# The last token chunk of Z moves from ScalarE to GpSimd, one product per pair of n

**Profiler page.** How to read it: one execution, slowest core, us unless ns; L and a number is a source line. 1 busy time by engine, 2 the same in 40 slices (tenths; PEclk the granted TensorE clock), 3 DMA queues, 4 the chain that set the end, 5 groups by cost and what they waited for, 6 DMA issues and landing times.

```text
span 515.3 us, 6513 instructions
## 1 busy us (share of the span) xinstructions
PE 430.3 (83%) x2021; PEld 256.1 (50%) x2021; DVE 299.1 (58%) x600; ACT 335.4 (65%) x736; POOL 254.3 (49%) x230
## 2 busy tenths in 40 slices
PE   5988988878889869889978689887886888999992
PEld 3433443344435434444534345444484576887881
DVE  0302473368473458856557997869569267553465
ACT  4245697795777696568699649795186298543242
POOL 2010064369456759657467956885554144332012
PEclk9999998989999979999988788979698799999997
DMA  6102400005200001401000413780210000000003
GB/s 223 41 0 83 125 32 31 20 0 128 80 22 26 16 21 31 116 20 37 25 21 2 110 55 103 227 303 23 107 58 1 2 0 1 0 3 1 1 34 129
DMA packets 18710, 29.11 MB, mean 56 GB/s; under 512 B 2698, under 2 KB 10676, under 8 KB 18420
## 3 DMA queue, kind: packets, MB, share of 16 engines
q1 hardware_dynamic: 18676, 28.70, 18.0%
HBM read 22.27 MB, written 2.23 MB: 48 GB/s over the span
## 4 chain that ended last, share of the span: by engine, by line
PE 47%; ACT 23%; DVE 8%; issue 7%; POOL 2%; ACTq 0%; POOLq 0%; DVEq 0%
ACT loop_buf L1022 10%; PE bank L535 9%; PE bank L670 7%; PE bank L551 7%; ACT front_a L1032 5%; PE bank L616 3%; PE bank L846 3%; PE bank L822 3%; PE bank L573 2%; ACT state L1056 2%; DVE state L1184 2%; PE bank L638 1%; PE bank L620 1%; PE bank L854 1%; PE bank L582 1%
## 5 line engine op out<-in xcount | busy, mean ns | idle before, releaser
L1184 DVE TENSOR_TENSOR_SCAN state<-front_a,bank 128x512 f32<-128x512 f32 x88 | 103.9, 1209 | 63.0 <-PE bank L535 37.9
L535 PE MATMUL bank<-ident,loop_buf 128*128 128x128 f32 x512 | 92.7, 302 | 37.4 <-ACT loop_buf L1022 36.9
L535 PEld LDWEIGHTS bank<-ident,loop_buf 128*128 128x128 f32 x512 | 64.4, 151 | 111.3 <-ACT loop_buf L1022 45.8
L1022 ACT ACTIVATE loop_buf<-copy,b_rows 128x256 f32<-128x256 f32 x252 | 105.2, 495 | 0.1
L1032 ACT ACTIVATE front_a<-loop_buf,a_neg 128x512 f32<-128x512 f32 x128 | 84.5, 711 | 6.3 <-DVE state L1184 3.3
L1560 POOL TENSOR_TENSOR state<-state,front_a 128x1024 f32<-128x1024 f32 x22 | 53.7, 2450 | 31.2 <-DVE state L1184 31.0
L1560 POOL TENSOR_TENSOR state<-state,c_own 128x1024 f32<-128x1024 f32 x22 | 51.8, 2358 | 31.0 <-DVE state L1184 31.0
L1184 DVE TENSOR_TENSOR_SCAN copy<-front_a,bank 128x512 f32<-128x512 f32 x40 | 47.6, 1212 | 33.2 <-PE bank L535 20.4
L551 PE MATMUL bank<-front_c,conv_raw 128*128 128x512 f32 x128 | 60.9, 608 | 2.2 <-ACT front_c L897 0.9
L670 PE MATMUL bank<-state,fold 128*64 128x512 f32 x176 | 55.0, 705 | 0.0
L551 PEld LDWEIGHTS bank<-front_c,conv_raw 128*128 128x128 f32 x128 | 23.2, 197 | 23.1 <-issue 21.3
(11 more groups left out here) (202 smaller groups left out, 730.3 us busy)
## 6 DMA issues: line engine op xcount, KB each, us to landing
front_a<-c_stage SPq DMA_DIRECT2D x32, 128.0 KB, 2.9
c_own<-c_stage SPq DMA_DIRECT2D x32, 128.0 KB, 3.0
loop_buf<-front_b SPq DMA_DIRECT2D x32, 128.0 KB, 2.3
copy<-in_L_attn_x SPq DMA_DIRECT2D x4, 512.0 KB, 3.8
front_b<-in_L_ffn_wo SPq DMA_DIRECT2D x1, 2048.0 KB, 10.3
copy<-in_L_ffn_wq SPq DMA_DIRECT2D x1, 2048.0 KB, 8.3
out<-loop_buf SPq DMA_DIRECT2D x3, 512.0 KB, 2.9
conv_raw<-in_L_attn_conv_w SPq DMA_DIRECT2D x2, 512.0 KB, 3.8
```

The lines of the kernel that those rows point to most:

```text
L535: return pe.transpose(dst, src, ident[:])
L1022: act.activation(zed[:, g % NZ, c, :, i, :], du_rows[b % 2][:, c, :].rearrange("p (k d) -> p k d", k=2 * KD), ACT.Copy, scale=b_rows[:, b ...
L1184: dve.tensor_tensor_scan(state[t % NH][:, j, :], decay[:, u % NDA, :], bank[BU_BANK[u % NBU]][:], 0.0, ALU.mult, ALU.add).then_inc(scanned, 1)
```

**Timings so far.**

| | before |
|---|---|
| time, median of 3 runs | 518.41 us (515.31 to 520.69) |
| profiled execution | 517.08 us |
| span of its profile | 515.3 us |
| busy: PE (TensorE) | 430.3 us, 83% |
| busy: ACT (ScalarE) | 335.4 us, 65% |
| busy: DVE (VectorE) | 299.1 us, 58% |
| busy: POOL (GpSimd) | 254.3 us, 49% |
| Z on ScalarE (L1022), 252 products of 256 columns | 105.2 us, 495 ns each |
| decays on ScalarE (L1032), 128 of 512 columns | 84.5 us, 711 ns each |
| chain that ended last | PE 47%, ACT 23% (L1022 10%, L1032 5%), DVE 8%, POOL 2% |

**Task.**

```python
u = silu(xs)
A = -jnp.exp(A_log)
dbc = u @ W_x
delta = softplus(dbc[..., :dtr] @ W_dt + b_dt)
Bm = dbc[..., dtr:dtr + n]
Cm = dbc[..., dtr + n:]
deltaA = jnp.exp(einsum('bld,dn->lbdn', delta, A))
deltaBu = einsum('bld,bln->lbdn', delta * u, Bm)
def step(h, inp):
    dA, dBu, c = inp
    h = dA * h + dBu
    return (h, einsum('bdn,bn->bd', h, c))
```

**Modification.** GpSimd makes the last chunk (c = 3) of every pair from the second on, in one product of 512 columns, and ScalarE makes the other three. GpSimd does it after the weighing of step t - 1: pair 1 in step 0, and pair t // 2 + 2 in each odd step t. ScalarE made the same chunk in its odd step t for pair t // 2 + 1. The first pair is made as before, by ScalarE and VectorE.

```diff
         def z_count(g, c):
-            return 2 * (c + 1) if g == 0 else C + 2 * C * (g - 1) + 2 * (c + 1)
+            return 2 * (c + 1) if g == 0 else C + 2 * (C - 1) * (g - 1) + 2 * (c + 1)
...
# TensorE, turn_bu
                         if g == 0 and c >= C // 2:
                             pe.wait_ge(z_dve, 2 * (c - C // 2 + 1))
+                        elif c == C - 1:
+                            pe.wait_ge(z_pool, g)
                         else:
                             pe.wait_ge(z_act, z_count(g, c))
...
# ScalarE
             for t in range(B * NST):
-                if t % 2 and t < T_LAST:
-                    make_z(t // 2 + 1, C - 1)
                 for u in range(2 * t + 2, min(2 * t + 4, NU)):
                     make_decay(u)
...
# GpSimd
+            def make_z(g):
+                b, m, c = g // NPAIR, g % NPAIR, C - 1
+                wait_drained(pool, ("du1", b))
+                wait_drained(pool, ("cr", b))
+                if g >= NZ:
+                    pool.wait_ge(bu_filled, 4 * (g - NZ + 1))
+                shape = [P, 2 * KD, 2, P // 2]
+                rows = du_rows[b % 2][:, c, :].rearrange("p (k d) -> p k d", k=2 * KD).unsqueeze(2).to_broadcast(shape)
+                cols = b_rows[:, b % 2, c, 2 * m:2 * m + 2].unsqueeze(1).unsqueeze(3).to_broadcast(shape)
+                pool.tensor_tensor(zed[:, g % NZ, c], rows, cols, ALU.mult).then_inc(z_pool, 1)
...
             for t in range(B * NST):
                 if t >= 1:
                     weigh(t - 1)
+                if t == 0:
+                    make_z(1)
+                elif t % 2 and t // 2 + 2 < B * NPAIR:
+                    make_z(t // 2 + 2)
                 for b, piece in tails(t):
                     tail(b, piece)
                 for b, piece in fronts(t):
                     front(b, piece)
```

More of the change, by code:

```diff
@@ L391, in block_kernel @@
         z_dve = sem("z_dve")
+        z_pool = sem("z_pool")
         bu_filled = sem("bu_filled")
```

**Effect.** Change in run time: -4.3%.

| | before | after |
|---|---|---|
| time, median of 4 runs each | 517.12 us (515.31 to 520.69) | 495.56 us (493.67 to 495.87) |
| ratio, 95% interval | | 0.957 (0.9524 to 0.9616) |
| profiled execution, its span | 517.08, 515.3 us | 495.50, 493.8 us |
| busy PE | 430.3 us | 415.6 us |
| busy ACT | 335.4 us | 310.8 us |

The kernel became 21.6 us faster, twice the forecast 11 us and 1.4 us under the forecast range. In the profiled pair TensorE's last sum of weighed states starts at 348.6 us where it was 370.2, and what follows takes as long as before (145.2 against 145.1 us). ScalarE's first Z product is 2.1 us earlier too (55.1 against 57.2 us); that part lies ahead of the stage that was changed, so the loop stage itself gave 19.5 us in this pair.

The account below looks back on a forecast made before the run. The prediction took TensorE as nearest its limit in the loop stage, most often held up by ScalarE. 17 us gained less 6 lost, about 11 us, gave 507 us, range 497 to 516.

Parts of the forecast that it names:

- The wait for the last chunk: Loop stage: TensorE no longer waits for ScalarE's last-chunk products behind front pieces in about half of 31 pairs; 15 to 20 us gained.
- The price on GpSimd: Near each batch's softplus pieces, the new product uses up GpSimd's 1.9 us slack; 3 to 9 us lost over three batches.
- The idle time that the prediction set against the products: GpSimd idles 59.4 us on scans before its weighings, so 37 us of new products fit in most pairs.
- ScalarE's relief: Loop stage: 62 of ScalarE's 252 Z products leave it, at 0.40 us each on the chain, some 25 us.
- ScalarE's decays also come to the front once Z is shorter: ScalarE in the loop stage: listed after the GpSimd loss, against the gain, with no size given.
- The way to the slower side: TensorE waits for GpSimd's queue through whole batches, 1.2 us in most of 31 pairs; about 525 us; chance of slower 0.07.

**Why the prediction was right in direction and wrong in size.**

The forecast was 507 us (497 to 516): 17 us gained where TensorE waits for the last chunk of Z, less 6 us lost on GpSimd. The measured gain was 21.6 us (517.12 to 495.56 us, ratio 0.957).

**The main cause.** The last chunk of Z stood in ScalarE's queue, and the change removed two things at once: a product that TensorE waited for, and 26.3 us of ScalarE's busy time. Each was worth about half. With ScalarE still making its two products per pair into space that nobody reads, the kernel gained 2.0% (514.92 to 504.37 us); the remaining 2.3%, some 11.7 us by the ratios and 8.8 us by the plain times, came only when ScalarE no longer made them.

**The wait for the last chunk: right.** The prediction read from the chain that ScalarE served a front piece first and the last products after it, with TensorE stopped, and took 15 to 20 us for this. The run with ScalarE's work kept carries GpSimd's load as well; if the two simply add up, its 10.4 us net plus the 4.3 to 6.5 us of that load are 15 to 17 us. Only reordering ScalarE's products ahead of that step's front pieces, with no work moved and nothing new on GpSimd, gave 1.7%, about 9 us. The traces go the same way: TensorE's transposes waited 36.9 us for Z on ScalarE before and 22.8 us with the last products kept but not waited for, 14.1 us less.

**The price on GpSimd: right in size, its place not found.** Forecast were 3 to 9 us, 6 in the sum. Leaving out 30 of the 31 products took the ratio from 0.957 to 0.9486, 4.3 us; adding the same products to the kernel before, unused, took it to 1.0126, 6.5 us. Each figure has an uncertainty of several us, but both lie in the range. The idle time that the prediction set against the products, 59.4 us in which GpSimd waits for scans, holds one wait of 24.8 us ahead of the first weighing, so 34.6 us of it was left for 33.6 us of products. The place was forecast as the weighings that TensorE's sums need. The trace after shows TensorE waiting 0.8 us for one weighing, but 0.7 us with GpSimd's products left out. A longer wait of another kind stands at the turn to the last batch (timeline: start, us, engine, line, operation):

```profile
263.83 2.36 POOL L1548 TENSOR_TENSOR front_b<-front_b 128x1024 f32<-128x1024 f32 x1
...
266.32 2.34 POOL L1553 TENSOR_TENSOR copy<-front_b,copy 128x1024 f32<-128x1024 f32 x1
268.62 2.36 POOL L1561 TENSOR_TENSOR state<-state,front_a 128x1024 f32<-128x1024 f32 x1
268.81 1.94 PE L536 MATMUL bank<-ident,copy 128*128 128x128 f32 x8 [2.95 <-POOL copy L1553]
...
270.93 2.36 POOL L1561 TENSOR_TENSOR state<-state,c_own 128x1024 f32<-128x1024 f32 x1
...
273.24 1.05 POOL L1574 TENSOR_TENSOR loop_buf<-copy,b_rows 128x512 f32<-128x512 f32 x1
```

GpSimd works here without a gap, and TensorE waits 2.95 us for the product of delta and u that the next batch's Z is made from. The kernel before waited 0.8 us in all for that product. Still this isn't the price of the new products, for with 30 of the 31 left out the same wait is there:

```profile
260.89 2.34 POOL L1553 TENSOR_TENSOR copy<-front_b,copy 128x1024 f32<-128x1024 f32 x1
...
263.37 1.06 PE L536 MATMUL bank<-ident,copy 128*128 128x128 f32 x8 [3.14 <-POOL copy L1553]
```

So neither wait shows where the price is paid. What does differ in that trace is that the scans waited 25.6 us for the transposes where it is 34.4 us with the products; why wasn't settled. GpSimd also stood 4.4 us before one of its products, at the turn to the second batch, until ScalarE had copied that batch's rows; whether this cost time on the path isn't shown.

**The step that failed.** The prediction put ScalarE's relief at some 25 us of work, but counted it only where TensorE waited for the last chunk, 17 us in the sum. What stands behind the removed products in ScalarE's queue was put at nothing: "ScalarE's decays also come to the front once Z is shorter" stands among the losses, without a price, and the case for the slower side speaks of "a gain that the decays cancel". It was a gain, 2.3% or 11.7 us by the ratios. ScalarE makes the decays in order behind the Z products, and the scans' waits for them were 27.0 us before, 24.7 us with the products kept on ScalarE but waited for by nobody, and 11.0 us after the change. This term is about what was missing: the prediction's own sum (17 less 6, 11 us) is close to what the run with ScalarE's work kept gained, 10.4 us (7.8 to 13.1 us by its interval).

**The way to the slower side didn't come.** GpSimd's product would have had to hold TensorE up through whole batches. The transposes waited 0.2 us for it. It took 1.08 us in the mean (1.2 forecast), and GpSimd makes it one pair earlier in its loop than ScalarE did in its own.

Left open: the freed time also moves the other three chunks of Z and the front pieces earlier, and no run separates the decays from these. TensorE's waits for ScalarE's Z fell with the same step, from 22.8 to 17.1 us, and the decays' share of the chain that ended last stayed at 5%; that the decays carry that half rests on their waits alone. TensorE's mean granted clock rose from 0.927 to 0.948 of full with the change. Executions at an equal clock still differ by about 11 us for the first half and 8 us for the second, and what the clock adds isn't settled.

**What to carry to other kernels.**

When work leaves an in-order engine that the critical path visits, count two gains: the waits for that very product, and the earlier finish of everything that stands behind it in the queue. A run in which the engine still makes the product and nobody waits for it splits the two; here they were 2.0% and 2.3%. An engine's idle total doesn't make added work free: GpSimd was idle for 105 of the 305 us of the loop stage, and 33.6 us of products still cost about 4 to 7 us on the path. And a wait in the trace after a change isn't yet its price: the 3 us that TensorE waited for GpSimd at the turn to the last batch were there without the new products too.

**What the runs showed of the hardware that was not expected.**

VectorE's tiny instructions took as long as GpSimd's large ones beside them. Timeline of the kernel after, a stretch in which it takes a batch's chosen tokens:

```profile
190.75 2.35 POOL L1561 TENSOR_TENSOR state<-state,front_a 128x1024 f32<-128x1024 f32 x1
190.84 2.27 DVE L1274 TENSOR_TENSOR ranks<-ranks 128x4 f32<-128x4 f32 x1
193.06 2.37 POOL L1561 TENSOR_TENSOR copy<-copy,c_own 128x1024 f32<-128x1024 f32 x1
193.15 2.30 DVE L1275 TENSOR_SCALAR chosen<-ranks 128x4 f32<-128x4 f32 x1
195.38 1.04 POOL L1574 TENSOR_TENSOR loop_buf<-copy,b_rows 128x512 f32<-128x512 f32 x1
195.49 0.96 DVE L1278 TENSOR_SCALAR offset<-chosen 128x4 f32<-128x4 f32 x1
```

Each of these works on 4 columns, starts just after a GpSimd instruction and ends when that one ends. The first took 0.162 us in another batch of the same run and 2.27 us here. It has two inputs in SBUF; the Trainium skill, SBUF — State Buffer, section "Who interferes with whom", says that such a VectorE instruction contends with a GpSimd instruction that reads SBUF, and that one fully blocks the other; the trace agrees, 2.27 us beside 2.35 us. The other two have one tensor input and are held in the same way. It isn't what the change paid on GpSimd as far as the runs show: the `chosen` instruction took 1.585 us in the mean after, 0.875 before, but also 1.582 us with GpSimd's products left out. What it meets depends on where the two engines happen to stand.
